# A recommender tower in five blocks instead of four, with gapped ids, later weights and a copied dense part

### What does this kernel compute?

```python
e = jnp.stack([tbl_0[ids[:, 0]], ..., tbl_25[ids[:, 25]]], axis=1)       # 2048 x 26 x 128
combined = jnp.concatenate([dense[:, None, :], e], axis=1)
inter = jnp.einsum('bfd,bgd->bfg', combined, combined)
iu, ju = jnp.triu_indices(27, k=1)
z = jnp.concatenate([dense, inter[:, iu, ju]], axis=1)
h = jnp.concatenate([z, dense], axis=1)
h = jnp.maximum(h @ W_top1 + b_top1, 0.0)                                # 607 -> 512
h = jnp.maximum(h @ W_top2 + b_top2, 0.0)                                # 512 -> 256
y = h @ W_top3                                                           # 256 -> 1
```

### What does the change do?

The 16 tiles are cut into five blocks of 2, 4, 4, 4 and 2 tiles. The first and the last block look up 9 tables and gather 17 rows for each sample; the others look up 11 and gather 15. The ids of the first block come in one transfer ahead of time; those of later blocks are laid in three parts with a gap of at least one column between them, and the comparison reads and writes 513 columns (258 in the last block) instead of 512 (256). The weights are loaded at the planned time 24 instead of before the work begins. ScalarE copies each tile's transposed dense row into `dense_x`, which the dense part of the first layer reads in place of a strided view of `emb`. GpSimd's wait for the grams of the block before stands at the start of the third block and later ones, and no longer at the second. The row slots go from 8 to 7, the one-hot buffers from 10 to 8, and the planned times are new.

```diff
-BLOCK_LOOKUPS = [11] * 4
+
+BLOCK_TILES = [2, 4, 4, 4, 2]
+BLOCK_LOOKUPS = [9, 11, 11, 11, 9]
...
-    BLOCKS = BATCH // BLOCK
-    IN_BLOCK = BLOCK // TILE
+    BLOCKS = len(BLOCK_TILES)
+    FIRST_TILE = [sum(BLOCK_TILES[:b]) for b in range(BLOCKS + 1)]
+    BLOCK_OF = [b for b in range(BLOCKS) for _ in range(BLOCK_TILES[b])]
+    PLACE = [t - FIRST_TILE[BLOCK_OF[t]] for t in range(TILES)]
+    WIDE = [TILE * n for n in BLOCK_TILES]
...
+    EMB_AT = [(BLOCK - wide) // 2 * PAIR_WIDE for wide in WIDE]
...
-    ROW_SLOTS = 8
+    ROW_SLOTS = 7
...
-    HOTS = 10
+    HOTS = 8
     LIDS = 3
+
+    PARTS = 3
+    PADDED = [wide if b == 0 else -(-wide // PARTS) * PARTS for b, wide in enumerate(WIDE)]
+    LID_AT = [sum(PADDED[:b]) for b in range(BLOCKS + 1)]
...
-    FIRST, LENGTH, GROUP_TIME = 98.0, 94.0, 5.0
+    LENGTH = [2.9 + 5.5 * 4 * n + 3.7 * n for n in BLOCK_TILES[:1]]
+    for b in range(1, BLOCKS):
+        LENGTH.append(5.1 * BLOCK_TILES[b - 1] + (0.93 * BLOCK_LOOKUPS[b] + 5.7) * BLOCK_TILES[b])
+
+    WEIGHTS_AT = 24.0
+    L3_LATER, EARLY = 9.0, 12.0
...
+    def last_rows(b):
+        return ends(b) - 3.7 * BLOCK_TILES[b] + 3.5
...
-        return begins(b) + 4.8 + 5.8 * (i + h / 2)
+            return 9.0 + (5.3 if BLOCK_TILES[0] == 4 else 3.6) * (i + h / 2)
+        return begins(b) + 4.8 + (last_rows(b) - begins(b) - EARLY) / BLOCK_LOOKUPS[b] * (i + h / 2)
...
-        g = GROUP_NO[t, e] - GROUP_NO[t // IN_BLOCK * IN_BLOCK, 0]
-        return begins(t // IN_BLOCK) + GROUP_TIME * (g + 1) + 2.9
+        b = BLOCK_OF[t]
+        groups = BLOCK_TILES[b] * len(GROUP[t])
+        g = GROUP_NO[t, e] - GROUP_NO[FIRST_TILE[b], 0]
+        return last_rows(b) - (groups - 1 - g) * (last_rows(b) - begins(b) - 7.9) / (groups - 1)
...
-    at(-5, "weights_load")
+    at(-18.5, "first_lids")
+    at(WEIGHTS_AT, "weights_load")
     for k in range(len(LOOKS)):
-        at(look_time(k - LIDS, 1) + 2.0 if k >= LIDS else -30 + k, "lids", k)
+        if LOOKS[k][0] > 0:
+            at(look_time(k - LIDS, 1) + 2.0, "lids", k)
...
-        at(after + 27.0, "l3", b)
-    at(58, "weights")
+            at(after + 7.0 + (9.0 + 1.0 * n) * part, "h1", b, n)
+            at(after + 7.6 + (11.0 + 1.8 * n) * part, "l2", b, n)
+        at(after + 8.0 + 17.5 * part, "h2", b)
+        at(after + 8.0 + 17.5 * part + L3_LATER, "l3", b)
...
+        first_lids = nc.alloc_sbuf_tensor_at("first_lids", [128, BLOCK_LOOKUPS[0], WIDE[0]], i16, offset=room_at)
...
-        hot = sb("hot", [128, HOTS, BLOCK], fp32r)
-        lids = sb("lids", [128, LIDS, BLOCK], i16)
+        hot = sb("hot", [128, HOTS, max(PADDED) + 1], fp32r)
+        PART_WIDE = -(-BLOCK // PARTS) + 1
+        lids = sb("lids", [128, LIDS, PARTS, PART_WIDE], i16)
+        dense_x = sb("dense_x", [128, BLOCK])
...
+            def load_first_lids():
+
+                sp.dma_start(first_lids[:, :, :], bass.AP(ids_looked_up.tensor, 0, [[0, 128], [ids_looked_up.shape[1], BLOCK_LOOKUPS[0]], [1, WIDE[0]]])) \
+                    .then_inc(first_lids_in, 16)
+
             def load_lids(k):
-                wait(sp, hot_ready, CHUNKS * (k - LIDS + 1))
+                if k - LIDS >= BLOCK_LOOKUPS[0]:
+                    sp.wait_ge(hot_ready, CHUNKS * (k - LIDS + 1))
                 b, i = LOOKS[k]
-                sp.dma_start(lids[:, k % LIDS, :],
-                             ids_looked_up[i:i + 1, b * BLOCK:(b + 1) * BLOCK].to_broadcast([128, BLOCK])) \
+                sp.dma_start(lids[:, k % LIDS, :, 0:PADDED[b] // PARTS],
+                             ids_looked_up[i:i + 1, LID_AT[b]:LID_AT[b + 1]].to_broadcast([128, PADDED[b]])) \
                     .then_inc(lids_in[k % LIDS], 16)
...
-                if t % IN_BLOCK == 0:
-
-                    wait(pool, grams_done, t)
+                if PLACE[t] == 0 and BLOCK_OF[t] > 1:
+
+                    pool.wait_ge(grams_done, t)
...
+                    pe.matmul(bank, table_hl[:, i, 0, cols], hot[:, n % HOTS, 0:WIDE[b]], start=(c == 0), stop=False)
+                    pe.matmul(bank, table_hl[:, i, 1, cols], hot[:, n % HOTS, 0:WIDE[b]],
...
-                    x = dense_part
+                    x = dense_x[:, 0:WIDE[b]]
...
-                    wait(act, dense_used, t // IN_BLOCK)
-                at_pair = t % IN_BLOCK * 64 * PAIR_WIDE
+                    wait(act, dense_used, BLOCK_OF[t])
+                    act.activation(by_turn(dense_x[:, PLACE[t] * TILE:PLACE[t] * TILE + TILE]),
+                                   by_number(bank[:, 128 * n - 128:128 * n]), ACT.Copy)
...
-                    dve.wait_ge(lids_in[k % LIDS], 16 * (k // LIDS + 1))
+                if h == 0 and k < BLOCK_LOOKUPS[0]:
+                    dve.wait_ge(first_lids_in, 16)
+                elif h == 0:
+                    dve.wait_ge(lids_in[k % LIDS], 16 * len(range(k, BLOCK_LOOKUPS[0] - 1, -LIDS)))
+                b, i = LOOKS[k]
+                wide = PADDED[b]
+                ids = first_lids[:, i, :] if b == 0 else lids[:, k % LIDS, :, 0:wide // PARTS]
                 for c in range(h * CHUNKS // 2, (h + 1) * CHUNKS // 2):
                     n = k * CHUNKS + c
                     wait(dve, hot_used, n - HOTS + 1)
-                    dve.tensor_scalar(hot[:, n % HOTS, :], lids[:, k % LIDS, :],
+                    dve.tensor_scalar(hot[:, n % HOTS, 0:wide], ids,
...
+    ends = np.cumsum(BLOCK_TILES) * 128
+    low_ids = np.concatenate([low_ids[:, :ends[0]]] + [np.pad(low_ids[:, a:b], ((0, 0), (0, -(b - a) % 3)), constant_values=-1)
+                                                       for a, b in zip(ends[:-1], ends[1:])], axis=1)
```

More of the change, by code:

```diff
@@ L23 @@
 BAND = 5
-BLOCK = 512
+BLOCK = 128 * max(BLOCK_TILES)
 def pair_list():
@@ L53, in dlrm_tower @@
     TILES = BATCH // TILE
-    BLOCKS = BATCH // BLOCK
-    IN_BLOCK = BLOCK // TILE
+    BLOCKS = len(BLOCK_TILES)
[3 more added lines that the diff above has]
+    WIDE = [TILE * n for n in BLOCK_TILES]
+    assert len(BLOCK_OF) == TILES and all(n % 2 == 0 for n in BLOCK_TILES)
+    SECOND, PAIR_WIDE = 32, 59
+    EMB_AT = [(BLOCK - wide) // 2 * PAIR_WIDE for wide in WIDE]
     def grouped(features):
@@ L59, in grouped @@
         return [features[len(features) * e // n:len(features) * (e + 1) // n] for e in range(n)]
-    GROUP = [grouped(list(range(BLOCK_LOOKUPS[t // IN_BLOCK], FEATURES))) for t in range(TILES)]
+    GROUP = [grouped(list(range(BLOCK_LOOKUPS[BLOCK_OF[t]], FEATURES))) for t in range(TILES)]
     GROUP_USES = [(t, e) for t in range(TILES) for e in range(len(GROUP[t]))]
     GROUP_NO = {use: n for n, use in enumerate(GROUP_USES)}
-    ROW_SLOTS = 8
+    ROW_SLOTS = 7
     WARM_UP = 22
@@ L84, in at @@
         timed.append((time, len(timed), step))
-    FIRST, LENGTH, GROUP_TIME = 98.0, 94.0, 5.0
+    LENGTH = [2.9 + 5.5 * 4 * n + 3.7 * n for n in BLOCK_TILES[:1]]
[3 more added lines that the diff above has]
+    L3_LATER, EARLY = 9.0, 12.0
     def begins(b):
-        return 3.0 if b == 0 else 3.0 + FIRST + LENGTH * (b - 1)
+        return 3.0 + sum(LENGTH[:b])
     def ends(b):
-        return begins(b) + (FIRST if b == 0 else LENGTH)
+        return begins(b + 1)
+    def last_rows(b):
+        return ends(b) - 3.7 * BLOCK_TILES[b] + 3.5
     def look_time(k, h):
@@ L121, in dlrm_tower @@
     for b in range(BLOCKS):
[L122 to L135, removed]
+        rows_at, first = last_rows(b), FIRST_TILE[b]
+        for j in range(BLOCK_TILES[b]):
+            t = first + j
+            at(rows_at - 3.0 if j == 0 else rows_at + 0.5 + 3.6 * (j - 1), "gram", t)
+            at(rows_at + 0.4 if j == 0 else rows_at + 0.5 + 3.6 * j + 0.1, "turn", t)
+            at(rows_at + 0.5 + 3.6 * (j + 1) + 0.2, "pairs", t)
         after = ends(b)
@@ L138, in dlrm_tower @@
         for c in range(3):
-            at(after + 5.0 + 0.1 * c, "z", b, c)
-            at(after + 6.5 + 4.0 * c, "l1", b, c)
+            at(after + 5.5 + 0.1 * c, "z", b, c)
+            at(after + 6.5 + (0.5 + 0.9 * BLOCK_TILES[b]) * c, "l1", b, c)
+        part = BLOCK_TILES[b] / 4
         for n in range(N1):
-            at(after + 16.0 + 1.0 * n, "h1", b, n)
-            at(after + 18.6 + 1.8 * n, "l2", b, n)
-        at(after + 25.5, "h2", b)
-        at(after + 27.0, "l3", b)
-    at(58, "weights")
+            at(after + 7.0 + (9.0 + 1.0 * n) * part, "h1", b, n)
+            at(after + 7.6 + (11.0 + 1.8 * n) * part, "l2", b, n)
+        at(after + 8.0 + 17.5 * part, "h2", b)
+        at(after + 8.0 + 17.5 * part + L3_LATER, "l3", b)
+    at(WEIGHTS_AT + 12.0, "weights")
     STEPS = [step for _, _, step in sorted(timed)]
@@ L162, in dlrm_tower @@
     for b in range(1, BLOCKS):
-        t = b * IN_BLOCK
+        t = FIRST_TILE[b]
         assert STEP_NO["l1", b - 1, 3] < STEP_NO["embed", t, len(GROUP[t]) - 1]
@@ L218, in dlrm_tower @@
         lids_in = [sem(f"lids_in{s}") for s in range(LIDS)]
+        first_lids_in = sem("first_lids_in")
         weights_in = sem("weights_in")
```

(43 more changed lines are left out.)

33 lines of the change are left out of this document (15 added, 18 removed).

### What does the profiler show before the change?

How to read it: one execution, slowest core, us unless ns; L and a number is a source line. 1 busy time by engine, 2 the same in 40 slices (tenths; PEclk the granted TensorE clock), 3 DMA queues, 4 the chain that set the end, 5 groups by cost and what they waited for, 6 DMA issues and landing times.

```text
span 428.6 us, 7915 instructions
## 1 busy us (share of the span) xinstructions
PE 379.9 (89%) x3308; PEld 274.0 (64%) x3308; DVE 224.4 (52%) x414; ACT 145.6 (34%) x320; POOL 258.4 (60%) x248
## 2 busy tenths in 40 slices
PE   7738976359999979988999979989999979989997
PEld 7626855248566648878566648878466558879442
DVE  2927995005843539805944439806935349707300
ACT  2432743211322234442322234443222334442321
POOL 6888888760477777760477777760577777750000
PEclk9986989859999999999999999999999999999999
DMA  5992222210022132420122132320122232210000
GB/s 199 388 319 74 61 76 55 68 51 10 26 65 71 49 81 62 104 69 9 28 68 66 53 84 59 103 69 9 34 73 61 55 76 74 68 44 5 2 0 0
DMA packets 19872, 30.74 MB, mean 72 GB/s; under 512 B 5657, under 2 KB 13977, under 8 KB 19836
## 3 DMA queue, kind: packets, MB, share of 16 engines
q0 software_dynamic: 7680, 15.74, 14.3%
q1 hardware_dynamic: 12148, 14.48, 10.9%
q10 hardware_dynamic: 8, 0.01, 0.0%
HBM read 30.21 MB, written 0.01 MB: 70 GB/s over the span
## 4 chain that ended last, share of the span: by engine, by line
PE 67%; POOL 21%; issue 6%; DMA 3%; ACT 2%; POOLq 0%
POOL rows L340 21%; PE mix_ps L420 16%; PE emb_ps L363 11%; PE emb_ps L364 11%; PE mix_ps L393 8%; PE emb_ps L393 7%; PE mix_ps L431 6%; PE emb_ps L374 4%; DMA rows<-table,gather_ids 3%; PE mix_ps L439 2%; PE emb_ps L405 1%; ACT h L508 1%; ACT emb L469 1%; DMA gather_ids<-ids_gathered 0%; ACT emb L459 0%
## 5 line engine op out<-in xcount | busy, mean ns | idle before, releaser
L340 POOL DMA_INDIRECT rows<-table,gather_ids x240 | 257.4, 1073 | 123.3 <-issue 70.1
L536 DVE TENSOR_SCALAR hot<-lids,row_number 128x512 fp32r<-128x512 int16 x352 | 160.3, 504 | 91.1 <-PE emb_ps L364 80.4
L363 PE MATMUL emb_ps<-hot,table_hl 128*128 128x512 f32 x352 | 153.0, 435 | 10.6 <-DVE hot L536 10.6
L364 PE MATMUL emb_ps<-hot,table_hl 128*128 128x512 f32 x352 | 139.3, 396 | 0.0
L363 PEld LDWEIGHTS emb_ps<-hot,table_hl 128*128 128x128 f32 x352 | 67.4, 191 | 30.3 <-issue 14.6
L469 ACT ACTIVATE emb<-emb_ps 128x512 f32<-128x512 f32 x64 | 43.6, 687 | 109.6 <-PE emb_ps L374 108.4
L364 PEld LDWEIGHTS emb_ps<-hot,table_hl 128*128 128x128 f32 x352 | 67.4, 191 | 18.7 <-issue 6.3
L459 ACT ACTIVATE emb<-emb_ps 128x512 f32<-128x512 f32 x44 | 50.2, 1141 | 80.5 <-PE emb_ps L364 80.5
L374 PE MATMUL emb_ps<-ident,rows 128*128 128x128 f32 x256 | 40.6, 285 | 22.2 <-DMA rows<-table,gather_ids 22.2
L546 DVE STREAM_TRANSPOSE turned<-mix_ps 32x832 uint32<-32x832 uint32 (+1 forms) x24 | 25.2, 1049 | 63.8 <-PE mix_ps L393 63.4
L374 PEld LDWEIGHTS emb_ps<-ident,rows 128*128 128x128 f32 x256 | 31.7, 146 | 34.9 <-DMA rows<-table,gather_ids 25.5
(11 more groups left out here) (27 smaller groups left out, 106.6 us busy)
## 6 DMA issues: line engine op xcount, KB each, us to landing
lids<-ids_looked_up SPq DMA_DIRECT2D x44, 128.0 KB, 3.1
raw<-table SPq DMA_DIRECT2D x11, 512.0 KB, 10.2
rows<-table,gather_ids POOLq DMA_INDIRECT x240, 2.7
rows<-dense SPq DMA_DIRECT2D x16, 64.0 KB, 1.8
w_sb<-w_pairs SPq DMA_DIRECT2D x2, 256.0 KB
w_sb<-w SPq DMA_DIRECT2D x1, 512.0 KB
w_sb<-w_dense SPq DMA_DIRECT2D x1, 256.0 KB
w_stage<-w_dense SPq DMA_DIRECT2D x1, 256.0 KB
```

What stands on the lines that cost most here:

```text
L340: pool.indirect_dma_start(out=rows[:, use % ROW_SLOTS, q, :], out_offset=None, in_=tables[GATHERED[g]], in_offset=bass.IndirectOffsetOnAxi ...
L363: pe.matmul(bank[:, :], table_hl[:, i, 0, cols], hot[:, n % HOTS, :], start=(c == 0), stop=False)
L364: pe.matmul(bank[:, :], table_hl[:, i, 1, cols], hot[:, n % HOTS, :], start=False, stop=(c == CHUNKS - 1)).then_inc(hot_used, 1)
L536: dve.tensor_scalar(hot[:, n % HOTS, :], lids[:, k % LIDS, :], row_number[:, c:c + 1], None, ALU.is_equal).then_inc(hot_ready, 1)
```

### How long did it take before?

| | before |
|---|---|
| time, median of 3 runs | 428.83 us (428.31 to 429.2) |
| profiled execution, its own time | 430.39 us |
| span in the profile | 428.6 us |
| mean granted TensorE clock | 0.968 of full speed |
| PE busy | 379.9 us (89%) |
| POOL busy | 258.4 us (60%) |
| DVE busy | 224.4 us (52%) |
| ACT busy | 145.6 us (34%) |
| PE busy in the third block, 207.3 to 302.7 us (28.70 + 15.78 + 30.69 + 15.85) | 91.0 of 95.4 us |
| the VectorE comparison, min/median/max over the kernel | 466/482/730 ns |
| a gather on POOL, min/median/max over the kernel | 938/946/2427 ns |
| chain that ended last, by engine | PE 67%, POOL 21%, issue 6%, DMA 3%, ACT 2% |

### What was predicted before the run?

Gathers were taken to bound full blocks, TensorE close behind: 147 us after two blocks, 338 after two more of 95.3, 391 after the last, 412 with the tail; half the gapped ids' gain gave 404, range 393 to 414.

### Faster or slower?

| | before | after |
|---|---|---|
| time, median | 429.01 us (428.31 to 429.79, 4 runs) | 409.17 us (408.56 to 409.67, 4 runs) |
| profiled execution, its own time | 430.39 us | 408.56 us |
| span in the profile | 428.6 us | 406.6 us |
| PE / DVE / ACT / POOL busy | 379.9 / 224.4 / 145.6 / 258.4 us | 375.6 / 291.6 / 149.8 / 236.6 us |
| mean granted TensorE clock | 0.968 | 0.983 |

The account below looks back on a forecast made before the run.

Parts of the forecast that it names:

- gathers set the pace before: Full block: 60 gathers at 1,023 ns with gaps, 79.4 us, plus 15.94 us idle make 95.3; TensorE busy 91.0.
- GpSimd running on from the first block into the second: Second block: gathers continue without a stop, 60 at 1.32 us end at 131; 15.9 of drain gives 147.
- The gathers' gain was counted at half: All gathers: gapped ids gain each up to 0.08 us, 14 to 17 us in all; about half expected, giving 404.
- The sum without the gaps: Whole kernel: 147 us for two blocks, 338 after two full ones, 391 after the last, 412 with the tail.
- only widens the slack behind the gathers: Full blocks: contiguous dense part falls from 7.22 us to about 3.5, counted as a saving in the last block alone.
- The gaps, forecast at 8 us off: Gapped ids: about half of 14 to 17 us from faster gathers, taking the forecast from 412 to 404.
- The comparison was taken to cost nothing below twice its 509 ns: Full block: slower only if 88 comparisons at 1.1 us plus 12.6 of turning hold it at 109, about 440; slower 0.05.
- The last block: forecast 53 us: Last block, two tiles: 34 gathers take 45 us, then a drain of 8.4, ending at 391.
- the drain: Last gather to last gram: 15.9 us in a full block; with two tiles, less two grams of 3.75, 8.4.
- The tail, forecast at 21 us: After the last gram: from 30.6 us, halved layers save about 8.6, dense part's 7.22 gives way to some 6.
- The first block: forecast 60.4 us: First block, two tiles: 34 gathers end at 52 us, then a drain of 8.4.
- The pace of 1.44 us a gather: First block: before, 60 gathers reached 89.3 us, 1.44 each; 34 at that pace end at 52.

### Why was the prediction right in its time and direction, and wrong in what limits a block?

**The main cause.** The kernel went from 429.0 to 409.2 us, 20 us. No single part made it. Each part was undone by itself in the changed kernel, and the times were compared by their ratios to the kernel before. Letting GpSimd run on from the first block into the second is worth 4.6 us (0.964 without it against 0.9532), the gapped ids 4.0 us (0.9626), the contiguous dense part 3.5 us (0.9613) and the later weights nothing that the runs resolve (0.9539). The five blocks with none of these are 5 us faster than before (0.9882), by a tail of 18.0 instead of 30.6 us; what their new plan, fewer buffers and single transfer of the first ids do apart from each other was not run. These add up to 17 of 20 us, and each has an uncertainty of some 2 us, so the missing 3 are within the noise. The parts do need each other: put alone into the kernel before, the gapped ids brought nothing (1.0005), since TensorE then waited for comparisons, and the dense copy nothing (1.0013), since TensorE waited for gathers anyway.

**That gathers set the pace before: right.** Making TensorE's dense part cheaper in the old kernel changed nothing (ratio 1.0013), as it must where 60 gathers of 1.32 us and a drain of 15.94 us make up the 95.3 us of a block.

**That GpSimd running on from the first block into the second would help: right.** The second block was forecast at 87 us and took 85.7; with the stop put back the kernel took 414.98 us instead of 409.17.

**The gathers' gain was counted at half: the size was wrong, and that the sum came out near was in part luck.** The prediction gave each gather half of its 0.08 us. It got all of it: 946 ns in every full block, 75 us for 60 with the 0.3 us between them. By the prediction's own sum, 60 gathers and 15.9 us until the last grams, a full block should then have taken 91 us. It took 93.8, because GpSimd's wait behind a full block's gathers grew from 15.94 to 19.0 us. TensorE, not GpSimd, ended the block: the chain went from 21% on GpSimd to none and 82% on TensorE. Without any wait for grams the changed kernel took 409.11 us, the same.

**The sum without the gaps: 412 us, and the kernel with its ids in one piece took 413.51.** Its parts were off in both directions. The first two blocks ended at 141.7 us, not 147, and the tail was 19.2, not 21. But the two full blocks took 97.9 and 96.5 us, not 95.3, and the last 55.6, not 53. The prediction had said that TensorE's cheaper dense part "only widens the slack behind the gathers". It did, and the slack had a price: TensorE stood idle for 3.49 us, its granted clock was then 0.50, and the next 128 `gram` matmuls took 6.3 us instead of 3.9. The five blocks with a strided dense part, also without gaps, waited 1.04 and 0.87 us at these places, and their full blocks took 95.2 and 95.3 us. The gaps, forecast at 8 us off, brought 4.0: 6.8 in the two full blocks, where they also removed this loss (3.8 us of it), less 2.5 in the other blocks.

**The comparison was taken to cost nothing below twice its 509 ns: wrong, and this is the step that failed.** It rose to 741 ns, and TensorE's weight loads waited for it 25.8 us over the kernel where they had waited 0.2 before, and 8.2 in the changed kernel with its ids in one piece. VectorE was busy only 71 of the block's 93.8 us, so by busy time it looked harmless. But TensorE interleaves lookups, layers and transposes in a fixed order with eight one-hot buffers. A lookup needs eight comparisons, and back to back these came one every 0.66 us (12 in 7.95 us), 5.3 us for a lookup whose 16 matmuls take TensorE 3.7 us at 0.23 us each. With GpSimd's wait for grams taken out in both cases, a full block took 91.3 us with comparisons of 506 ns and 94.1 with 741, and the kernel 402.73 and 409.11 us. So the slow comparison cost 6.4 us at less than one and a half times its 509 ns.

**That TensorE's saving "only widens the slack behind the gathers": wrong after the change.** It held for the old kernel. With freed gathers TensorE is the limit, and with the strided dense part put back, the changed kernel's third and fourth blocks took 2.4 and 2.1 us more and the kernel 3.5 us.

**The last block: forecast 53 us, took 56.45.** Its 34 gathers were done 42.5 us into the block, not 45. What was too small is the drain, the time from there to the last gram: 14.0 us, not 8.4. The prediction took two grams of 3.75 us off the drain of a full block, but the two that remain take 9.6 us by themselves (377.85 to 387.4), and the last gather has yet to land and be transposed before the second of them. The tail, forecast at 21 us, took 19.2.

**The first block: forecast 60.4 us, ended at 57.75.** Its gathers ran at 975 ns on average, not at the 1,246 ns of the old first block, so they were done at 46 us, not 52; the drain was 11.8 us, not 8.4, and took back half of that. The pace of 1.44 us a gather was taken over without a cause. The cause is VectorE's comparisons of 512 elements: with gapped ones put alone into the kernel before, the gathers of its first block took 994 ns, and with comparisons of 256, as here, 975.

**What the runs showed beyond it.** The gap is one of two cures for the same trouble, and the dearer one. With the ids in one piece and the gathers never stopped for grams, each gather is slower (1,013 ns in the third block) but GpSimd no longer idles 19 to 23 us a block, and the kernel took 402.73 us. Giving some of TensorE's lookups to GpSimd on top of that made it 392.23 us.

### What carries over to other kernels?

When two engines are within a few per cent of each other in a stage, price a change for both: what frees the first is worth only the distance to the second, and what it charges the second counts too, even where the second seems to have time to spare. An engine that feeds another in a fixed order through few buffers can hold it up well below full busy time, so compare its time for one unit with its consumer's time for that unit, and read the waits of the weight loads beside PE's busy share. Before you make an engine's operations faster, look for a wait that makes it stop altogether: here removing the stop and keeping the slower operations was worth 6 us more. And slack is not free: where TensorE stood idle 3.49 us for a gather, the next `gram` took 6.3 us instead of 3.9.

### What did the runs show of the hardware?

**A VectorE comparison has two speeds, and the shape of the source beside the destination chooses.** 512 elements took 486 ns and 256 took 343 (medians), 0.56 ns for each further element; three gapped parts of 171 written to one run of 513 took 737 ns and three of 86 took 470 at the least, 1.05 ns for each further element. 513 in one piece and two gapped parts of 256 stayed fast. The Trainium skill, "Vector Engine (DVE) Microarchitecture Reference", § 5.1 Performance modes, states that a one-source operation in SBUF runs at two elements a cycle over both read ports if its outermost non-unit dimension is even, or odd with source and destination of equal size. By that rule, three source parts against one destination run fall out of the mode, and 513 against 513 and two parts of 256 stay in it. These traces agree: the first shape and its 86-wide sibling are slow, the other two fast.

**The fast comparison slows gathers issued by GpSimd, and how much depends on its length.** The gather's mean beside 512-wide fast comparisons was 1,022 ns in a full block and 1,246 ns in the first block of the kernel before, where VectorE also prepares the tables; with slow comparisons it was 946 and 994. The Trainium skill, "SBUF — State Buffer", § Who interferes with whom, states that VectorE in a two-port mode and GpSimd exclude each other for a whole instruction; the direction agrees. But beside fast comparisons of 256 elements there was next to no slowing. Of the kernel with its ids in one piece, the last block, 336 to 378 us:

```profile
L377 POOL DMA_INDIRECT rows<-table,gather_ids x34 | 32.2, 947 | 27.3 <-PE emb_ps L430 17.3 <-issue 10.1
L580 DVE TENSOR_SCALAR hot<-lids,row_number 128x256 fp32r<-128x256 int16 x72 | 22.5, 384 | 16.4 <-PE emb_ps L401 16.3
```

34 gathers took 947 ns on average next to 72 comparisons of 384 ns. Why a lock for a whole instruction should leave these alone was not tried; that part of a gather can wait without being longer is only a guess. It means that splitting a comparison in two may free the gathers without leaving the fast mode; this was not run.

**A strided moving operand doubles a matmul's time.** Eight matmuls of the dense part took 7.2 us, read at a stride of 59 elements, and 3.7 us contiguous; one record lasted 1,073 and 615 ns. The granted clock was 1.00 in both.

**TensorE's granted clock fell behind an idle stretch.** With ids in one piece TensorE waited 3.49 us for a gather; from 219 to 223 us the granted clock was 0.50, the lower of its two levels, and 128 `gram` matmuls took 6.3 us instead of 3.94. In the kernel before, the wait at this place was 1.31 us, the granted clock of the rest of the block was 1.00 and the matmuls took 3.87 us.
